# Score products over 32 rows, four head pairs at once, and one bank for all projections, in a two-layer decoder

### What does this kernel compute?

```python
# c0
scores = jnp.einsum('bhqd,bhkd->bhqk', qh, kh) / np.sqrt(D_K)
scores = jnp.where(causal, scores, -jnp.inf)
out = jnp.einsum('bhqk,bhkd->bhqd', softmax(scores), vh)  # then @ Wo.T, residual, layer norm
# s1
scores = jnp.einsum('bnqd,bnkd->bnqk', q, k) / jnp.sqrt(h)
out = jnp.einsum('bnqk,bnkd->bnqd', softmax(scores), v)   # residual, layer norm
# c1: the 32 largest scores of each row alone enter the softmax and the sum
```

### What does the change do?

In c0 and s1 the keys are kept in two copies, one for each head of a pair, as c1 does, and a score product contracts the 32 rows of its pair. The four products of a group are issued one behind the other, on four different groups of 32 rows and into four PSUM banks, once every four units behind `behind(u)`; the masks of c0 follow the four products. Before, each unit's product was issued ahead of `behind(u)`, three units early. One PSUM bank now serves transposes of x, all projections and the output; their places in the order move, and the loop body holds one batch instead of three.

```diff
-    AHEAD = 2 if top else 3
+    AHEAD = 2 if top else 4
-        kz = core.sb(f"{tag}_kz", [P, KC, 2 if top else NH // KC, S])
+        kz = core.sb(f"{tag}_kz", [P, KC, 2, S])
-        j_bank = [core.ps(f"{tag}_j{n}") for n in range(2)]
+        j_bank = core.ps(f"{tag}_j")
...
-            with engine.Fori(STEP, last_base - AHEAD * STEP + 1, AHEAD * STEP) as i:
-                for n in range(AHEAD):
-                    body(i + n * STEP if n else i, (n + 1) % AHEAD, False, False)
+            with engine.Fori(STEP, last_base - STEP + 1, STEP) as i:
+                body(i, False, False)
...
-                    if top:
-                        rows = slice(32 * j, 32 * j + 32)
-                        moving = kz[rows, m, :, 0:seen]
-                    else:
-                        rows = slice(0, P)
-                        moving = kz[:, m, 2 * j:2 * j + 2, 0:seen]
+                def ready_to_score(i, u):
+                    m, qt, j = unit(u)
+                    if qt == 0 and j == 0:
+                        pe.wait_ge(q_ready, i + u // HALF * HALF + HALF)
+                        pe.wait_ge(k_ready, i + u // HALF * HALF + HALF)
+                    wait_reuse(pe, s_read, i + u + 1 - AHEAD)
+                def products(u):
+                    rows = slice(32 * j, 32 * j + 32)
+                    return nc.tensor.matmul(fold(s_bank(u)[:, :], 2)[:, :, 0:seen],
+                                            qT[rows, m, qt * P:(qt + 1) * P], kz[rows, m, :, 0:seen],
+                                            start=True, stop=not causal)
+                def score_four(i, u):
+                    for member in range(u, u + PAIRS):
+                        ready_to_score(i, member)
+                    done = [products(member) for member in range(u, u + PAIRS)]
+                    if causal:
+                        done = [mask(member) for member in range(u, u + PAIRS)]
+                    for last in done:
+                        last.then_inc(s_ps, 1)
...
                     for u in range(UNITS):
-                        if u + AHEAD < UNITS or not last:
-                            score(i, n, u + AHEAD)
+                        if top and (u + AHEAD < UNITS or not last):
+                            score(i, u + AHEAD)
                         behind(i, first, u)
-                        if u == 1:
-                            project_q(i, 1)
-                        if u == 2:
-                            project_k(i, 1)
-                        if u in (4, 5) and not first:
-                            tail(i - STEP, u - 4)
-                        if u in (7, 8):
-                            project_v(i, 1, u - 7)
-                        if u == 9 and not last:
+                        if not top and u % PAIRS == PAIRS - 1 and (u + 1 < UNITS or not last):
+                            score_four(i, u + 1)
+                        if u == 3:
+                            project_v(i, 1)
+                        if u in (5, 6) and not first:
+                            tail(i - STEP, u - 5)
+                        if u == 7 and not last:
                             turn_x(i + STEP)
-                        if u == 10 and not last:
-                            project_q(i + STEP, 0)
+                        if u == 9 and not last:
+                            project_qk(i + STEP, 0)
                         if u == 11 and not last:
-                            project_k(i + STEP, 0)
-                        if u in (12, 13) and not last:
-                            project_v(i + STEP, 0, u - 12)
+                            project_v(i + STEP, 0)
+                        if u == 13 and not last:
+                            project_qk(i + STEP, 1)
...
-                def key_rows(j, m, pair):
-                    for h in (2 * pair, 2 * pair + 1):
-                        nc.scalar.activation(kz[:, m, h, :], j_bank[m][:, S:2 * S], ACT.Copy,
-                                             scale=g.head_mask[:, h:h + 1]).then_inc(k_ready, 1)
+                        else:
+                            last = nc.scalar.activation(kz[:, m, h, :], j_bank[:, S:2 * S], ACT.Copy,
+                                                        scale=g.pair_mask[:, h:h + 1])
```

More of the change, by code:

```diff
@@ L598, in probT, with s_bank @@
             return group_weights[qt][:, j, :, :, :]
-        def s_bank(n, u):
-            return s_banks[(UNITS * n + u) % AHEAD]
+        assert UNITS % AHEAD == 0
+        def s_bank(u):
+            return s_banks[u % AHEAD]
         def o_bank(m):
@@ L670, in _, with body @@
                 pool.wait_ge(w.loaded, w.loads)
-                def body(i, n, first, last):
+                def body(i, first, last):
                     for u in range(UNITS):
@@ L689, in turn_x, with project_qk @@
                     wait_reuse(pe, v_ready, j)
+                    wait_reuse(pe, norm.summed, j - STEP)
                     for k in range(KC):
                         for t in range(QT):
-                            last = nc.tensor.transpose(j_bank[1][:, k * S + t * P:k * S + (t + 1) * P],
+                            last = nc.tensor.transpose(j_bank[:, k * S + t * P:k * S + (t + 1) * P],
                                                        xb[:, t, k * P:(k + 1) * P], g.ident[:, :])
                     last.then_inc(xT_ps, STEP)
-                def project_q(j, m):
+                def project_qk(j, m):
                     if m == 0:
@@ L705, in project_q @@
                     for k in range(KC):
-                        nc.tensor.matmul(j_bank[m][:, 0:S], w.wq[:, k * D + m * P:k * D + (m + 1) * P],
+                        nc.tensor.matmul(j_bank[:, 0:S], w.wq[:, k * D + m * P:k * D + (m + 1) * P],
                                          xT[:, k, :], start=k == 0, stop=k == KC - 1)
-                def project_k(j, m):
                     for k in range(KC):
-                        last = nc.tensor.matmul(j_bank[m][:, S:2 * S], w.wk[:, k * D + m * P:k * D + (m + 1) * P],
+                        last = nc.tensor.matmul(j_bank[:, S:2 * S], w.wk[:, k * D + m * P:k * D + (m + 1) * P],
@@ L713, in project_k @@
                                                 cT[:, k, :], start=k == 0, stop=k == KC - 1)
                     last.then_inc(qk_ps, HALF)
[L716 to L729, removed]
@@ L731, in score, with project_v @@
-                def score(i, n, u):
+                def project_v(j, m):
+                    pe.wait_ge(q_ready, j + (m + 1) * HALF)
+                    pe.wait_ge(k_ready, j + (m + 1) * HALF)
+                    for t in range(QT):
+                        for k in range(KC):
+                            last = nc.tensor.matmul(j_bank[:, t * P:(t + 1) * P], cT[:, k, t * P:(t + 1) * P],
+                                                    w.wv[:, k * D + m * P:k * D + (m + 1) * P],
+                                                    start=k == 0, stop=k == KC - 1 and w.bv is None)
+                        if w.bv is not None:
+                            last = nc.tensor.matmul(j_bank[:, t * P:(t + 1) * P], g.ones_row[:, :],
+                                                    w.bv[0:1, m * P:(m + 1) * P], start=False, stop=True)
+                    last.then_inc(v_ps, HALF)
@@ L747, in score, with mask @@
-                    last = nc.tensor.matmul(out, qT[rows, m, qt * P:(qt + 1) * P], moving,
-                                            start=True, stop=not causal)
+                    rows = slice(32 * j, 32 * j + 32)
+                    return nc.tensor.matmul(fold(s_bank(u)[:, :], 2)[:, :, 0:seen],
+                                            qT[rows, m, qt * P:(qt + 1) * P], kz[rows, m, :, 0:seen],
+                                            start=True, stop=not causal)
+                def mask(u):
+                    _, qt, _ = unit(u)
+                    out = fold(s_bank(u)[:, :], 2)[:, :, qt * P:(qt + 1) * P]
+                    return nc.tensor.matmul(out, g.ident16[:, :], g.causal16[:, :, :], start=False, stop=True)
@@ L749, in score @@
+                def score(i, u):
+                    ready_to_score(i, u)
+                    products(u).then_inc(s_ps, 1)
+                def score_four(i, u):
+                    for member in range(u, u + PAIRS):
+                        ready_to_score(i, member)
+                    done = [products(member) for member in range(u, u + PAIRS)]
                     if causal:
-                        last = nc.tensor.matmul(out[:, :, qt * P:(qt + 1) * P], g.ident16[:, :],
-                                                g.causal16[:, :, :], start=False, stop=True)
@@ L790, in tail @@
                         pe.wait_ge(ctx_ready, i + STEP)
+                        pe.wait_ge(v_ready, i + STEP if isinstance(i, int) and i == last_base else i + 2 * STEP)
                     for k in range(KC):
@@ L811, in _, with body @@
                 pe.wait_ge(val_zeroed, 1)
[L812 to L819, removed]
```

(98 more changed lines are left out.)

26 lines of the change are left out of this document (11 added, 15 removed).

### What did one profiled run look like?

The page is one execution under the profiler, slowest core; times in us unless marked ns, Lnnn a source line. Parts: engine busy times, 40 slices in busy tenths (PEclk is TensorE's granted clock), DMA queues, the critical chain, the costliest instruction groups (busy, mean ns, idle before and its releaser), DMA issues. The chain is left out here.

```text
span 2405.3 us, 41541 instructions
## 1 busy us (share of the span) xinstructions
PE 1962.5 (82%) x9684; PEld 1288.8 (54%) x9685; DVE 1547.6 (64%) x5012; ACT 999.3 (42%) x3189; POOL 920.3 (38%) x1140
## 2 busy tenths in 40 slices
PE   1988999759999739999588788887998865999990
PEld 1775666536767526666344444444444443767670
DVE  1454566444444356676599999999999954444445
ACT  0116666311111126767366666666666631111110
POOL 0333444212222125555355555545555530232321
PEclk7999999779999869999666666666656657999995
DMA  9000000210000154000000000000000021111103
GB/s 338 34 0 10 10 10 9 105 36 33 33 33 33 40 200 146 2 0 0 27 6 1 6 5 1 5 5 1 5 1 5 1 80 55 33 33 33 33 28 109
DMA packets 57896, 92.89 MB, mean 39 GB/s; under 512 B 5968, under 2 KB 47760, under 8 KB 57232
## 3 DMA queue, kind: packets, MB, share of 16 engines
q1 hardware_dynamic: 39072, 60.39, 7.2%
q0 software_dynamic: 7488, 20.46, 2.6%
q10 hardware_dynamic: 11184, 10.49, 1.4%
HBM read 74.81 MB, written 16.52 MB: 38 GB/s over the span
## 5 line engine op out<-in xcount | busy, mean ns | idle before, releaser
L747 PE MATMUL c_s<-c_kz,c_qT 32*128 32x512 f32 (+2 forms) x512 | 317.3, 710 | 20.0 <-ACT c_prob L908 18.0
L1518 ACT ACTIVATE e_hid<-e_raw 128x512 f32<-128x512 f32 x156 | 98.3, 630 | 529.9 <-DVE e_raw L1548 529.9
L1034 DVE MATCH_REPLACE8 c_rest<-c_top,c_rest 128x256 f32<-128x256 f32 x768 | 307.7, 407 | 1.1 <-issue 0.4
L664 POOL TENSOR_TENSOR c_prob<-c_prob,c_inverse 128x512 f32<-128x512 f32 (+1 forms) x256 | 238.3, 933 | 149.8 <-DVE c_inverse L1004 139.8
L763 PE MATMUL c_t<-ident,c_prob 128*128 128x128 f32 x896 | 185.3, 336 | 131.9 <-POOL c_prob L664 131.8
L763 PEld LDWEIGHTS c_t<-ident,c_prob 128*128 128x128 f32 x896 | 123.5, 168 | 313.6 <-POOL c_prob L664 257.0
L1468 PE MATMUL e_u<-w_up,e_xgT 128*128 x624 | 285.3, 601 | 1.9 <-DVE e_xgT L1528 1.4
L1030 DVE MAX8 c_top<-c_rest 128x8 f32<-128x256 f32 x768 | 285.2, 412 | 0.8 <-DVE c_top L1030 0.7
L1489 PE MATMUL e_yb<-w_down,e_hidT 128*128 x1248 | 282.5, 380 | 1.1 <-DVE e_hidT L1536 1.1
L780 PE MATMUL c_o<-c_probT,c_val 128*32 128x128 f32 x1792 | 247.2, 341 | 0.9 <-DVE c_probT L1012 0.8
L1489 PEld LDWEIGHTS e_yb<-w_down,e_hidT 128*128 128x128 f32 x1248 | 231.7, 191 | 30.2 <-issue 2.5
(11 more groups left out here) (252 smaller groups left out, 3682.0 us busy)
## 6 DMA issues: line engine op xcount, KB each, us to landing
w_up<-in_L_up SPq DMA_DIRECT2D x16, 1024.0 KB, 13.8
w_down<-in_L_down SPq DMA_DIRECT2D x16, 1024.0 KB, 12.2
r_bias_up<-in_L_b_up SPq DMA_DIRECT2D x2, 4096.0 KB, 18.8
k_rows<-ys ACTq DMA_DIRECT2D x32, 256.0 KB, 2.8
c_cT<-in_ctxT SPq DMA_DIRECT2D x16, 256.0 KB, 2.6
x_rows<-x_all SPq DMA_DIRECT2D x2, 2048.0 KB, 8.4
x_all<-in_x SPq DMA_DIRECT2D x1, 2048.0 KB, 8.9
e_bias_down<-in_L_b_down SPq DMA_DIRECT2D x2, 1024.0 KB, 4.7
```

Of the source, the lines that this page charges most:

```text
L664: nc.gpsimd.tensor_tensor(slot[:, :, 0:n], slot[:, :, 0:n], spread(inverse[:, u % PROBS, :], n, 2), ALU.mult)\
L747: last = nc.tensor.matmul(out, qT[rows, m, qt * P:(qt + 1) * P], moving, start=True, stop=not causal)
L1034: last = nc.vector.match_replace(rest[:, u % 2, r % 2, h, :], top8[:, u % 2, h, r, :], src[h], NEG)
L1518: nc.scalar.activation(hid[:, c * 512:(c + 1) * 512], raw[:, c * 512:(c + 1) * 512], func)\
```

### What were the times without the change?

| | |
|---|---|
| median of 3 runs | 2408.8 us (2407.0 to 2408.85) |
| span of the profiled execution | 2405.3 us, 41541 instructions |
| PE busy, share of the span | 1962.5 us, 82% |
| DVE busy, share of the span | 1547.6 us, 64% |
| ACT busy, share of the span | 999.3 us, 42% |
| POOL busy, share of the span | 920.3 us, 38% |
| score products of s1 (first to last) | 883.9 to 1151.4 us |

### What was predicted before the run?

PE was taken to bound c0 and s1 before, DVE c1. s1 at 290 us against 274, c0 253 against 255 and c1 unmoved gave +14 us, taken as +11 since some extras fit into waits: 2420 us, range 2355 to 2470.

### What happened to the run time?

The kernel now needs 4.6% more time.

The changed kernel takes 2518.8 us (median of 4 runs, 2514.9 to 2519.6), the kernel before 2408.5 us: a ratio of 1.0456, 95% interval 1.0441 to 1.0471, slower by 110 us. The forecast was 2420 us.

A forecast was written before the change was run, and what follows sets the result against it.

The forecast's parts named there:

- DVE and PE take turns: c0 and s1: per four-unit group DVE idles 2.9 us for gather, turn, products and semaphores; group 7.8 us, 32 groups 250 us.
- some 5 us a batch: s1: extras on top, above all two blocks of query and key projections, partly in front of a gather; 40 us.
- c0 would gain 2 us: c0: DVE's 154 us plus 32 waits of about 2.6 us plus 16 us is 253 us against 255.
- should not move: c1: bound by DVE, busy 751 of 765 us, and keeps its score products, so no change in time.
- Other side: c0 and s1: gather and products overlap other work, hand-over about 1.7 us; s1 250, c0 225, near 2355 us; faster overall 0.41.
- A rival: PE loses its granted clock: PE, idle more often, loses clock as in c1 (0.63); turns and products lengthen, near 2465 us; no separate chance given.

### Why the prediction had the direction right and the size wrong

The forecast was 2420 us, 11 us slower, in a range of 2355 to 2470; the changed kernel takes 2518.8 us, 110 us slower. By the two traces the loss has three parts: 50 us in the loops of c0 and s1, 43 us in c1, 19 us in the starts of the three attentions. c0, s1 and c1 are the three attentions in their order; a turn is PE's transposes of one unit's weights, a gather its products of four units' weights with the values, and a hand-over the time that DVE waits for the next scores.

The main cause in c0 and s1 is that the scores lost their lead. With four products at once in four banks, PE can't make the next scores before ACT has read all four, and the program puts them behind a gather that needs DVE's last copy of the group. DVE waits for products 113.1 us in s1 instead of 15.0, though PE has less to do (226 us busy instead of 260); before, it waited 79.4 us for turns instead. Two runs show that the lost lead is the cause: with the four products moved ahead of the one turn that stood between them and the gather, the kernel took 2484.0 us, 35 less; and with two products at a time, two units early, it took 2365.3 us, against 2470.6 us for the same kernel with four at once (both with c1's output projection and the starts mended). In both runs the granted clock rose too, to 0.92 to 0.97 from 0.88 and 0.89, so a part of their gains may be the clock's. Raised by extra products alone, the clock left the hand-over in s1 at 3.07 us.

- *"DVE and PE take turns", about 2.9 us a group.* Right in mechanism and nearly in size: 3.04 us in s1, the start left out. The forecast's sum for s1 was 290 us, measured 307.0. The term that was mis-sized is the "some 5 us a batch" on top, 40 us: beside 157 us for DVE's cadence, as the forecast has it, and 94 us of hand-overs, some 56 us are left for it. DVE's residual add alone waits 16.6 us there for the output projection, which the change put one unit later in all three attentions.
- *c0 would gain 2 us.* It lost 19.3. The forecast took 2.6 us for a hand-over there; measured are 3.08 us (109.9 us in 32 waits, less 14.3 for the start), 15 us more in 31 of them. The residual add waits 16.5 us where it waited 3.5. The clock (1.00 before, 0.89 after) and the changes between thin and full products, some 0.2 us for a bundle, weren't in the sum either. With four extra full-height products ahead of each turn the clock was 0.99 in c0 and 0.97 in s1, and the kernel took 2497.3 us; c0 and s1 became 15 us shorter, which is about what the clock cost there, less the extra products' own time.
- *c1 "should not move", being bound by DVE.* This step failed worst: c1 was put at nothing and lost 43 us. The bound was read rightly, DVE's busy time is 759 us before and 761 after; but the diff also moved c1's output projection one unit later, and a bound engine stops for whatever it waits for. DVE's residual add waits 34.3 us more in seven batches. With that projection alone put back in c1, the kernel took 2482.9 us, 36 less.
- *The starts weren't in the sum.* With one bank, projections, their readers and the second projection block follow each other before the first score: +3.3, +6.6 and +9.4 us. With the first scores put ahead of that block the kernel took 2503.7 us, 15 less.
- *Other side, 2355 us if the hand-over were 1.7 us.* It wasn't, but the time near there (2365.3 us) is what two products at a time reach, with a second pair of banks that covers the hand-over, and with c1's projection and the starts mended.
- *"A rival: PE loses its granted clock", 2465 us.* The clock did fall, to 0.88 and 0.89, and was named; it was priced as a case of its own, where it came on top of the rest.

What stays open: c1 keeps some 9 us over the kernel before when its output projection is put back (797.6 us against 789.0); its trace shows DVE waiting for ACT longer (10.8 us against 5.4), 2.5 us in a wait that has no releaser in it, and 1.4 us more of busy DVE, but not why. No run put the output projection back in c0 and s1, so how much of their 50 us is due to its new place, as in c1, isn't shown; DVE's residual add waits some 30 us more there in both together.

### What carries over to other kernels?

When work is issued in larger bundles, ask first what gave the old order its lead: a bundle that fills all buffers turns a pipeline into turns taken, and the engine that was not the bound becomes the bound by waiting. With the buffers used as two halves in turn, the kernel here took 2365 us instead of 2471. And read a diff for every phase that shares the function: the phase whose arithmetic didn't change lost 36 us to one projection moved by one unit.

### What did the runs show of the hardware that was not expected?

- Products over 32 rows, one at a time between other work, lose TensorE's clock though PE hardly pauses: the granted clock was 0.50 in stretches busy 10.00 of 10 us, and it began to fall in one busy 9.32. Over 64 rows, in the same program, it stayed at 1.00. Why 32 rows differ from 64 stays open. The times with 128, 64 and 32 rows are 2392, 2447 and 2535 us; the kernels with 128 and 64 rows leave out the separation of the head pairs.
- Going from full to thin products and back costs PE some 0.2 us for each bundle of thin ones. The weights of the next operation are loaded only when the thin product has about ended (1.05 us after its start instead of 0.43), and the next full-height operation begins 1.05 us after the start of one thin product, 1.06 after two at once and 1.07 after four, where it began 0.86 to 0.97 us after a full-height one.
- Four products over different groups of 32 rows, 512 columns each, take 1.14 us together where one takes 1.02 to 1.13 us. From start to start of the next operation four take 1.07 us, and four full-height ones one behind the other 4 x 0.86 to 0.97 us, 3.2 to 3.6 times as long. The Trainium skill, "TensorE: Matmul & The Clock Gate", part "Packing small matmuls", has 3.07 times for four such tiles, which is near the lower end.
- Extra matmuls can make a kernel faster where PE waits (21 us here; by one profile each, 15 us in the stretches that had them), and slower where PE is nearly the bound (69 us).
